# Moving the second convolution half and the z projections to later places in TensorE's order, in a fused adaLN, Mamba and routed-expert kernel

### What is the reference?

```python
x_bf = x.astype(BF)                                   # x: 16 x 512 x 128, normalised and modulated
xz = x_bf @ in_proj_w.T
x_in, z = jnp.split(xz, 2, axis=-1)                   # 256 channels each
x_conv = silu(causal_depthwise_conv(x_in, conv_w, conv_b))     # 4 taps
proj = x_conv @ x_proj_w.T
dt_raw, B_ssm, C_ssm = proj[..., :64], proj[..., 64:80], proj[..., 80:]
delta = softplus(dt_raw @ dt_proj_w.T + dt_proj_b)
def step(h, inp):                                     # over 512 time steps, 256 channels x 16 states
    dt_t, u_t, B_t, C_t = inp
    h = exp(dt_t[:, :, None] * A[None]) * h + (dt_t * u_t)[:, :, None] * B_t[:, None, :]
    return h, jnp.sum(h * C_t[:, None, :], axis=-1)
y = scan(step) + x_conv * D_skip
x = x + ga * ((y * silu(z)) @ out_proj_w.T)
h = layernorm(x) * (1 + cb) + sb                      # then the routed experts, one of 8 per token
x = x + gb * experts(h)
```

### What was edited?

TensorE's list is reordered in the part that prepares the next chunk. The convolution of the second half moves from place 7.5 (after the sums of step 5) to place 8 (after the drive of step 8). The z projections of the first half move from 8 (after the drive of step 8) to 8.5 (after the sums of step 6), where those of the second half already stand. The instructions, their sizes, the order in which groups take the two banks, and the lists of the other engines are unchanged.

```diff
-           + [(7 + h / 2, f"conv{h}{b}") for h in range(HALVES) for b in range(CH_B)]
-           + [(8 + h / 2, f"z{h}{b}") for h in range(HALVES) for b in range(CH_B)]
+           + [(7 + h, f"conv{h}{b}") for h in range(HALVES) for b in range(CH_B)]
+           + [(8.5, f"z{h}{b}") for h in range(HALVES) for b in range(CH_B)]
...
-                if k in (7, 7.5):
-                    half = int(2 * (k - 7))
+                if k in (7, 8):
+                    half = int(k - 7)
                     if known(j, 1):
                         pe.wait_ge(s_convd, HALVES * (TAPS + 1))
                     for b in range(CH_B):
...
-                if k in (8, 8.5):
-                    half = int(2 * (k - 8))
-                    for b in range(CH_B):
-                        dst = claim(banks, f"z{half}{b}", i, j, i - 1)
-                        done(pe.matmul(dst, w_in[:, DI + half * P:DI + (half + 1) * P], hT[:, b * SEQ:(b + 1) * SEQ],
-                                       start=True, stop=True), f"z{half}{b}")
+                if k == 8.5:
+                    for half in range(HALVES):
+                        for b in range(CH_B):
+                            dst = claim(banks, f"z{half}{b}", i, j, i - 1)
+                            done(pe.matmul(dst, w_in[:, DI + half * P:DI + (half + 1) * P], hT[:, b * SEQ:(b + 1) * SEQ],
+                                           start=True, stop=True), f"z{half}{b}")
```

### What does the profiler show before the change?

One profiled execution on the slowest core, in us unless ns is written; L12 is line 12 of the kernel. 1 busy time (PEld: TensorE's weight loads), 2 busy tenths in 40 slices (PEclk: granted clock), 3 DMA queues, 4 the chain that ended last, 5 costly groups with the idle time before them and its releaser, 6 DMA issues.

```text
span 1030.9 us, 25089 instructions
## 1 busy us (share of the span) xinstructions
PE 740.9 (72%) x9094; PEld 633.2 (61%) x9124; DVE 900.0 (87%) x1380; ACT 674.6 (65%) x948; POOL 675.2 (65%) x291
## 2 busy tenths in 40 slices
PE   5377658667868686767767775877675751899995
PEld 2265556566557556655656565766564731899995
DVE  3799999999999999999999999999999944477774
ACT  7867678966887587768776877687653230454542
POOL 1177677666976696679667966886587353265765
PEclk9578889986997798889788987888796765899998
DMA  2401220141224113401431142114101726444542
GB/s 68 166 22 43 83 63 22 36 152 42 68 77 162 36 40 103 141 29 56 121 106 37 49 145 82 45 41 164 62 24 40 212 98 203 123 140 130 142 133 67
DMA packets 77438, 92.11 MB, mean 89 GB/s; under 512 B 8016, under 2 KB 62624, under 8 KB 77344
## 3 DMA queue, kind: packets, MB, share of 16 engines
q1 hardware_dynamic: 70944, 73.38, 23.5%
q0 software_dynamic: 6400, 17.34, 4.6%
HBM read 65.74 MB, written 20.76 MB: 84 GB/s over the span
## 4 chain that ended last, share of the span: by engine, by line
DVE 50%; PE 22%; issue 14%; ACT 6%; DMA 3%; POOL 2%; DVEq 1%; SPq 1%; ACTq 0%; POOLq 0%
DVE h L1150 39%; PE drive L1515 6%; PE y L1528 6%; PE y L1454 4%; DVE late_w L965 3%; PE side L1312 2%; DVE e_dt L998 2%; ACT decay L678 2%; POOL sorted_d L558 1%; DMA h<-mod_rows_d 1%; PE drive L1435 1%; DVE du_parts L1024 1%; DVE dt L1003 1%; PE side L1503 1%; ACT u L772 1%
## 5 line engine op out<-in xcount | busy, mean ns | idle before, releaser
L606 POOL TENSOR_TENSOR h<-h,c_rep 128x2048 f32<-128x2048 f32 x125 | 510.6, 4085 | 245.0 <-DVE h L1150 75.2
L1150 DVE TENSOR_TENSOR_SCAN h<-decay,drive 128x512 f32<-128x512 f32 x512 | 580.7, 1200 | 23.1 <-PE drive L1435 20.8
L678 ACT ACTIVATE decay<-dt,a_neg 128x1024 f32<-128x1024 bf16 x254 | 276.8, 1144 | 66.6 <-DVE h L1150 66.4
L1454 PE MATMUL y<-ident_f,h 128*128 128x128 f32 x2048 | 306.9, 314 | 3.6 <-POOL h L606 2.6
L1454 PEld LDWEIGHTS y<-ident_f,h 128*128 128x128 f32 x2048 | 282.8, 166 | 13.1 <-issue 4.1
L1435 PE MATMUL drive<-late_w,duT 64*128 64x64 bf16 x4096 | 109.6, 201 | 158.7 <-DVE h L1150 154.2
L1435 PEld LDWEIGHTS drive<-late_w,duT 64*128 64x128 bf16 x4096 | 82.2, 101 | 201.0 <-DVE h L1150 161.5
L628 POOL DMA_INDIRECT out<-h2T,ids x72 | 86.4, 1200 | 67.0 <-DVE h2T L1250 50.5
L558 POOL DMA_INDIRECT sorted_d<-h,slot_i x64 | 68.2, 1066 | 36.4 <-DMA h<-mod_rows_d 13.7
L902 ACT ACTIVATE u<-drive 128x512 f32<-128x512 f32 x72 | 42.7, 593 | 64.4 <-PE drive L1515 63.6
L1515 PE MATMUL drive<-decay,c_rep 128*128 128x128 f32 x576 | 69.5, 280 | 0.7 <-ACT decay L893 0.7
(11 more groups left out here) (167 smaller groups left out, 875.8 us busy)
## 6 DMA issues: line engine op xcount, KB each, us to landing
c_rep<-c_rows_d SPq DMA_DIRECT2D x64, 512.0 KB, 7.8
decay<-sorted_d SPq DMA_DIRECT2D x72, 128.0 KB
decay<-sorted_d SPq DMA_DIRECT2D x72, 64.5 KB
x_sb<-x_in SPq DMA_DIRECT2D x9, 512.0 KB, 4.0
x<-x_in SPq DMA_DIRECT2D x8, 512.0 KB, 5.9
h<-x SPq DMA_DIRECT2D x8, 512.0 KB, 3.5
h<-mod_rows_d SPq DMA_DIRECT2D x16, 256.0 KB, 11.2
late_w<-w_fc_in SPq DMA_DIRECT2D x8, 256.0 KB, 5.5
```

The lines of the kernel that those rows point to most:

```text
L606: pool.tensor_tensor(hk, hk, c_rep[:, pair, :, :], ALU.mult).then_inc(s_hc, 1)
L678: last = act.activation(decay[:, DECAY_SLOT[k], s, :], dt[:, half, :], ACT.Exp, scale=a_neg[:, half, 2 * pair + s:2 * pair + s + 1])
L1150: last = dve.tensor_tensor_scan(h[:, k % H_RING, s, t0], decay[:, DECAY_SLOT[k], s, t0], pairs[:, :, s], 0.0, ALU.mult, ALU.add)
L1454: last = pe.matmul(y[:, b, q * P:(q + 1) * P], h[:, k % H_RING, s, t0:t0 + P], ident_f[:, :], start=first and q == 0, stop=final and q == ...
```

### How fast was the old version?

| | |
|---|---|
| time, median of 3 | 1031.34 us (1030.41 to 1032.14) |
| the profiled execution | 1032.69 us, span 1030.9 us |
| VectorE busy | 900.0 us (87%) |
| TensorE matmuls busy | 740.9 us (72%) |
| GpSimd busy | 675.2 us (65%) |
| ScalarE busy | 674.6 us (65%) |
| scans on VectorE (line 1150) | 580.7 us in 512 instructions, 23.1 us idle before them |

### What was predicted before the run?

VectorE sets the pace, waiting 2.13 us for step 8's drive in seven turns (14.9 us); with ScalarE as next limit about 1.75 a turn lasts, 7 x 1.75 = 12.3 us, from 1031.3 to 1019 us, range 1015 to 1026.

### What happened to the run time?

The edit saved 0.76% of the run time.

The changed kernel takes 1023.46 us (median of 4 runs, 1022.34 to 1024.14) against 1031.2 us before, a ratio of 0.9924 with a 95% interval of 0.9906 to 0.9941. It is faster by 7.7 us. The forecast was 1019 us in a range of 1015 to 1026.

What follows compares the result with a forecast made beforehand.

Steps and rivals of the forecast that it cites:

- The drive goes into TensorE's idle 1.28 us, and VectorE finds it ready: Step 8's drive, 0.64 us of matmuls, fills TensorE's idle time before the second convolution half; VectorE's drive ready about 2.1 us earlier.
- The z projections come later but cost at most 0.2 us a turn: On ScalarE, the last z activation still ends near 381.1 to 381.3, against 381.09; 0 to 0.2 us a turn deducted.
- Of 2.13 us a turn 1.75 last, since ScalarE's logarithm has only 0.93 us of slack: At VectorE's softplus: 0.93 us slack plus 0.88 us ScalarE can move up, less later z, leaves about 1.75 a turn.
- ScalarE's limit: ScalarE works nearly without gaps up to the logarithm for VectorE's softplus, so only 1.81 of 2.13 us a turn last.
- the 0.4 us a turn that the prediction took off for ScalarE: The part of VectorE's 2.13 us wait not kept, through ScalarE's work up to the logarithm and later z, leaving about 1.75.
- The strongest way to no gain: Four z projections gathered behind step 6's sums make ScalarE, softplus and step 9's drive about 2 us late: near 1032 us.

### Why was the prediction right in direction and range, and too large in size?

**The main cause.** TensorE used to issue the second convolution half ahead of the drive of step 8, and VectorE stood 2.13 to 2.28 us in each of seven turns. With the convolution moved behind the drive, these waits vanish; all waits of the scans for the drive fall from 20.8 to 4.8 us. Of these 16.0 us, 8.3 us are given back, because VectorE now reaches the layer norms' shift while GpSimd still multiplies the states of step 9. The 17 shifts take 18.5 us instead of 10.2. 16.0 - 8.3 = 7.7 us, and the medians fell from 1031.2 to 1023.46 us. The profiled executions, from which the two terms are read, lie 9.0 us apart, so the exact match is partly chance. With the convolution alone moved the kernel took 1022.62 us; with the z projections alone it took 1032.06 us against 1031.82.

**"The drive goes into TensorE's idle 1.28 us, and VectorE finds it ready": right.** The drive is made at 369.39, TensorE then still waits 0.7 us for ScalarE before it starts the convolution at 370.74, and the scans of step 8 follow VectorE's statistics with no wait. The prediction put this at 7 x 2.13 = 14.9 us. The seven waits add up to 15.2 us in the trace of the kernel before, from 2.13 to 2.28 us each, and the scans' other waits for the drive shrank by 0.8 us, 16.0 us together.

**"The z projections come later but cost at most 0.2 us a turn": harmless, and in the full change not even later.** From the start of the second convolution half to the end of the last z activation it is 6.23 us instead of 6.33. With the z projections moved alone it was 6.9 us, 0.6 us more, and ScalarE's later wait for VectorE's shift took that up (0.32 us instead of 0.88).

**"Of 2.13 us a turn 1.75 last, since ScalarE's logarithm has only 0.93 us of slack": this is the step that failed.** The term of the sum was mis-sized: 16.0 - 8.3 = 7.7 us over seven turns is 1.1 us a turn, not 1.75. The prediction looked at ScalarE alone for the next limit and left GpSimd out. In the kernel before, GpSimd worked from the product of step 4 to that of step 9 with a single pause of 0.18 us, and ended 0.20 us ahead of VectorE's shift. That is 0.38 us of slack in all. In the five turns with scatters a VectorE that is 2.13 us earlier therefore runs into that product by 2.13 - 0.38 = 1.75 us, an estimate that the trace of the kernel before allowed; the shifts grew by 1.78 us. The pair of shifts takes 2.00 us there instead of 0.22 (1.46 us in the last of the five). In the first two turns, which have no scatters, the shifts take the 0.14 and 0.22 us of before. VectorE's scans show what each kind of turn brought. The first scans of the kernel start 0.50 us later than before (41.31 against 40.81), and those near the end of the second turn 3.64 us earlier (210.78 against 214.41), so the two turns without a hold brought 4.1 us, 2.1 a turn. That is nearly the whole wait, and more than 1.75. Behind the shifts of the last turn that prepares a chunk VectorE is 7.7 us ahead, so the five turns with a hold brought 4.1 us together, 0.8 a turn.

**What shows that it is GpSimd.** With a memset of 0.96 us added to GpSimd's list 20 us ahead of the shift, the shifts took 2.87 us and the kernel 1029.15 us. With one of its products halved (part of the computation left out), the shifts took 0.33 us and the kernel 1016.29 us. In every one of these kernels the shifts end within 0.13 us of the product's end when they are held: 388.42 behind 388.30, 390.23 behind 390.12. "SBUF — State Buffer" of the Trainium skill, in its section on the two separate sides of SBUF, says that the port pair shared by VectorE and GpSimd "is an **exclusive lock**, not a bandwidth split", taken by whichever starts first for its whole instruction. The trace agrees: an instruction of 8 elements a partition, 0.14 us when free, lasts until a 4.08 us product is over.

**Where ScalarE's limit stands.** It was no limit in the changed kernel: the logarithm ended 0.93 us ahead of its use. Only with the shortened product was this slack used up, as it ended at 394.30 and was taken up at 394.33, and even there VectorE stood only 0.1 us in all for it. That kernel's 1016.29 us lies 14.9 us below the 1031.2 us before, more than the 12.3 us forecast. So the 0.4 us a turn that the prediction took off for ScalarE didn't show there. It isn't a pure test of that sum, since a shorter product also takes work off GpSimd elsewhere in the turn.

**The strongest way to no gain, the z projections making ScalarE and the softplus late, didn't come about.** Moving them alone left the time where it was (ratio 1.0004, 0.9995 to 1.0014).

**What stays open.** Making GpSimd's row of work shorter by an earlier scatter took the shifts down to 1.29 us but lengthened the diagonal weights at step 5 from 0.67 to 1.15 us, and the time, 1022.26 us, can't be told from the changed kernel's. A placement that frees GpSimd with the whole computation kept was not found here.

### What carries over to other kernels?

When a wait on the busiest engine is taken away, look for the next limit on every engine that works beside it, and measure how long each has run without a wait: here GpSimd had 0.4 us of slack after 34 us of work with a single pause of 0.18 us, and it took half the gain. A hold by GpSimd is not listed as a wait. It shows as a tiny instruction with a long duration, and as an engine that is busy for longer with the same work (907.9 us against 900.0), so compare the mean time of each group of instructions between two traces as well as the waits.

### What did the hardware show that was not expected?

The hold does not end with the first product if another follows at once. In the last scanning turn one shift takes 8.17 us, as two products run back to back (8.28 us in the kernel before, so it plays no part in the difference). VectorE and GpSimd in the changed kernel:

```profile
777.43 0.97 POOL L558 DMA_INDIRECT sorted_d<-h,slot_i  x1 [0.30 <-issue]
...
778.39 8.17 DVE L972 SCALAR_TENSOR_TENSOR shift<-mv,rstd 128x8 f32<-128x8 f32 x1
...
778.42 8.10 POOL L606 TENSOR_TENSOR h<-h,c_rep 128x2048 f32<-128x2048 f32 x2
```

By its record the held shift starts 0.03 us ahead of the products (0.15 us in the kernel before, 786.00 against 786.15), while a scatter of GpSimd is just ending. So these records don't show that the engine whose record starts first goes first.

The second surprise is what is held. A float32 instruction with one tensor input, SBUF to SBUF, was held like one with two (1.98 us against 2.00), where I had expected it to go through. "VectorE: DVE Perf Modes" of the Trainium skill, in its section on the mode 2×_2P, says that a single-source instruction between SBUF operands can use both read ports for the one tensor. The trace agrees as far as it goes: such an instruction was held, while the scans, with one input in PSUM, ran beside the products at their usual 1.2 us. But being single-source and in SBUF doesn't decide it alone, since VectorE's statistics, eight of them on 128x128 float32 in SBUF, took 1.61 us beside a product and 1.62 us without one.
